# Projection tiles reordered, stack transfers that wait only for what they overwrite, the output bias added under the projection, and a look-ahead that is thin at item changes

## Chip, cores and metric

The kernel runs on the 8 cores of one Trainium2 chip. The metric is the device time in microseconds (us) of the slowest core. All values are float32; a product in full accuracy is made of three TensorE matmuls on a high and a low part of each operand (`triple`).

## What is computed

Two transformer layers on x of shape (2, 2048, 512). Each core computes 512 rows of one batch entry; keys and values are made for all 2048 rows of that entry on each core. The first layer (window attention and feed forward) is the same in both kernels. The change is in the second layer:

```python
h = sln(hidden, w, ...)                       # layer norm, scaled and shifted by the condition
qkv = (h @ Wqkv.T + bqkv).reshape(B, N, 16, 32, 3)
energy = einsum('bhqd,bhkd->bhqk', q, k)      # over all 2048 rows
att = softmax(energy, axis=-1) / D ** 0.5
out = einsum('bhqk,bhkd->bhqd', att, v)
out = out @ Wp.T + bp
h1 = out + hidden
result = sln(h1, w, ...) + h1
```

## The kernel before

Five phases follow one another: `window_attention`, `feed_forward`, `project_qkv`, `full_attention`, `output`. In each, every engine runs a list of instructions written out by hand, and semaphores join them. P = 128 rows, D = 512, C = K = 4, NB = 4 blocks of 512 rows.

**feed_forward** ends with four tiles of x2: DVE multiplies by the gate (L976), POOL adds the residual (L881, `x2_done`), SP stores them to x2 in DRAM (L828, `stored`). Ahead of these stores SP issues `sync_first` of the next phase, which loads the first four tiles of x2 for it.

**project_qkv** makes q for the core's own 512 rows and k and v for all 2048. Its order is the list TILES: 36 tiles of (kind, block b of 512 rows, part n of the 512 features), in the order q0, k0, v0, k1, v1, k2, k3, v2, v3 with four parts each. TensorE runs 12 matmuls per tile (`project`, L72 to L74). ACT evacuates a tile with its bias into `fh` (L1320), DVE makes the low part `fl` (L1379), and SP stores both. `fh` and `fl` are rings of four slots, by the part n. A part is also a head group: groups 0 and 1 go straight into the stacks `qst` and `kst` in SBUF, three transfers of 256 KB per tile (L1261, L1264, semaphores `early.back[g]`, 48 per tile), each into 32 partitions; groups 2 and 3 go to DRAM, two transfers (L1268, `f_stored`). `slot_free` (L1231) makes ACT wait until the slot's last contents are stored. The ones rows of the stacks (L1273) are two transfers with rows of 32 KB.

Beside this the phase normalises the rows of the blocks 1 to 3, twelve tiles t: SP loads (L1244, LOAD), DVE takes statistics (L1360, STATS), POOL makes rstd (L1288), DVE normalises (L1371, NORM), TensorE turns the tile (L1433, TURN), ACT does the affine and the high part (L1331, L1337), POOL the low part (L1294). These steps stand at fixed tile numbers; the turn of t = 2 follows tile 6.

**Lookahead.** The softmax needs the maximum of each row of scores before the exponentials. A look is one matmul of scores (L1093) and one reduction by DVE (L1112). There are 256 looks (4 items of 64) and 4 turns of the maxima (L1086), one list of 260 slots; they are spread over the projection (128 slots, `LOOKS`) and the attention. Three PSUM banks hold looks, so a look waits for the reduction of the third before it. After an item's last look DVE reduces over the blocks (L1118), TensorE turns, DVE splits the result and SP copies it into the stack.

**full_attention** has 4 items (head groups) of 16 tiles kt of 128 keys, 64 tiles in all, called 0 to 63 here. In a tile TensorE makes four scores (L1612), and the values of the tile before (L1633); ACT makes four exponentials into `prob`, a ring of four tiles (L1548). The sums of the exponentials are spread: for the kt in PE_SUMS TensorE sums them (L1617), for the others POOL (L1526) or DVE (L1585) adds the tiles up in `acc`, which is summed once. An exponential waits until the slot of four tiles ago has been used. In the tiles kt = 2, 3, 4 DVE finishes the item before: two reciprocals (L1558) and a product (L1562, `on_done`), and the next item's first sum on TensorE waits for it. `SPLIT_O` and `SPLIT_W`, not touched by the change, put further DVE work at fixed tiles, after the looks of that tile in DVE's order:

```python
SPLIT_O = {(END - 1, 12): 0, (END - 1, 13): 1, (END, 5): 2}   # L1476; tiles 44, 45 and 53
SPLIT_W = (END - 1, 14)                                       # tile 46
```

split_o is L1571 and L1573: o plus a bias, in a high and a low part.

**output** projects by Wp, whose products for three of the four items run in the tiles 52 to 63 of the attention (`tensor_first`). The residual with its bias, `xres`, is loaded at tile 48; POOL adds the bias b_p (L1736, `add_bias`), interleaved with its additions of the last item, and TensorE adds xres to the product with an identity matmul (L1807).

Of the kernel before, what the change touches and what calls it, by code (L numbers as in the profile page):

```python
# [18 lines left out]
F32 = mybir.dt.float32  # L19
# [724 lines left out]
def feed_forward(nc, whole, common, dram, x1, x2, mods, cols, w1, w2, rows, next_w, win, T):  # L744
# [8 lines left out]
    with ExitStack() as stack:  # L753
# [247 lines left out]
        def tensor(pe):  # L1001
# [25 lines left out]
            for b in range(NB):  # L1027
                for c_ in range(J + 1):
# [11 lines left out]
                    gated=(gated_done, K * NB), stored=[(x_, 16 * (K // 2) * NB) for x_ in stored], weights=next_weights)  # L1040
# [131 lines left out]
def project_qkv(nc, whole, common, dram, x2, q_hl, k_hl, ones_d, cols, w, rows, early, looks, bvs, scale, before, ended, T):  # L1172
# [8 lines left out]
    with ExitStack() as stack:  # L1181
# [7 lines left out]
        hf = m.at("hf", [P, 2, C, P], F32, early.qst_at[2])  # L1189
# [22 lines left out]
        V_AT = [i - f for i, f in enumerate(F_AT)]  # L1212

# [6 lines left out]
        LOAD = {NORM_AT[t - RING] + 1: t for t in range(RING, LN_TILES)}  # L1220
# [11 lines left out]
        def slot_free(eng, i):  # L1232

            kind, b, g = TILES[i]
            if kind == "q":
                return
            if g < 2:
                eng.wait_ge(early.back[g], 48 * (b + 1))
            else:
                eng.wait_ge(f_stored[g - 2], 32 * (b + 1))  # L1240

        def load(sp, t):
            wait(sp, xn_done, t - RING + 1)
            sp.dma_start(xw[:, t % RING], x2[(t + K) * P:(t + K + 1) * P, :]).then_inc(x_loaded[t % RING], 16)  # L1244

        def sync_first(sp):

            sp.wait_ge(*before.more["up"])
            for t in range(RING):
                load(sp, t)  # L1250

        def sync(sp):
            def store(i):
# [4 lines left out]
                hi, lo = fh[:, g].bitcast(F32), fl[:, g].bitcast(F32)  # L1258
# [712 lines left out]
```

## Time and profile before

| | us |
|---|---|
| median of 3 runs | 1070.75 (1070.09 to 1071.68) |
| profiled execution, its time | 1073.58 |
| profiled execution, span of the slowest core (7) | 1071.8 |
| spans of the other cores | 1060.8 to 1070.9 |
| TensorE busy on core 7 | 996.1 (93%) |
| DVE, ACT, POOL busy | 657.2, 427.7, 355.7 |

The profile is one execution, taken on the slowest core. Times of a row start at the span's first instruction. Matmuls are pipelined and their ends are modelled, so in TensorE's rows the starts tell the pace: 0.23 us from one matmul of 512 columns to the next at the full granted clock. Projection starts near 691.6, the attention near 841, and the tiles 52 to 63 near 1012.

### The profile page before, as it was taken

Reading aid. Unit: us, or ns where it says so; the run is one execution under the profiler, and the core shown is the slowest. Engines: PE = TensorE matmul, PEld = TensorE weight load, DVE = VectorE, ACT = ScalarE, POOL = GpSimd, SP = SyncE. Lnnn points to the kernel's source line nnn. Section 1 sums busy time; section 2 is a strip of 40 time slices with the busy share of each in tenths; the row PEclk is TensorE's granted clock in tenths of the full one; section 3 lists DMA queues with packets and bytes.
Section 4 is the critical chain, followed back from the end, with each engine's and each line's share of the span. In section 5 each row is a group of like instructions: output and inputs, shape, how many; then the busy total and the mean of one; then the engine's idle time right before and its main releaser. Section 6 shows DMA issues by size and latency. Waiting matters only on the chain.

```text
span 1071.8 us, 13365 instructions; the slowest of 8 cores (1060.8 to 1071.8 us)
## 1 busy us (share of the span) xinstructions
PE 996.1 (93%) x5037; PEld 725.5 (68%) x5037; DVE 657.2 (61%) x914; ACT 427.7 (40%) x1012; POOL 355.7 (33%) x231
## 2 busy tenths in 40 slices
PE   3768999999999999999999999969999999999997
PEld 2546777787887887888788788857878544444343
DVE  5588668778773554233324435436889756566994
ACT  2233334455644431221212132233531566665664
POOL 1463340112201232011202203122210398888791
PEclk9988999999999999999999999989999999999999
DMA  9803110311222801200110141194677307010201
GB/s 257 240 11 108 49 41 33 135 63 50 61 89 87 238 20 40 59 10 11 50 59 10 50 129 39 58 173 100 128 121 148 80 1 147 2 40 1 60 1 40
DMA packets 42954, 81.35 MB, mean 76 GB/s; under 512 B 4202, under 2 KB 4670, under 8 KB 42691
## 3 DMA queue, kind: packets, MB, share of 16 engines
q1 hardware_dynamic: 40772, 76.39, 26.9%
q10 hardware_dynamic: 2118, 4.11, 1.8%
q8 instruction: 40, 0.66, 0.3%
q14 instruction: 24, 0.20, 0.1%
HBM read 57.79 MB, written 14.75 MB: 68 GB/s over the span
## 4 chain that ended last, share of the span: by engine, by line
PE 78%; DVE 9%; SPq 4%; DMA 4%; ACT 3%; issue 2%; POOL 0%; DVEq 0%; ACTq 0%; POOLq 0%
PE psum L72 17%; PE psum L74 17%; PE psum L73 17%; PE psum L1093 6%; PE psum L1633 5%; PE psum L1612 5%; PE psum L1617 2%; PE psum L723 2%; DVE win_pr L582 2%; SPq L312 1%; PE psum L701 1%; PE psum L674 1%; DVE win_xn L463 1%; PE psum L688 1%; DMA all_qst<-qkv_fh 1%
## 5 line engine op out<-in xcount | busy, mean ns | idle before, releaser
L1112 DVE TENSOR_REDUCE all_mx<-psum 128x1 f32<-128x512 f32 x256 | 163.3, 682 | 65.4 <-PE psum L1093 64.9
L1548 ACT ACTIVATE l_prob<-psum 128x512 f32<-128x512 f32 x256 | 133.3, 603 | 77.8 <-PE psum L1612 73.5
L1526 POOL TENSOR_TENSOR l_acc<-l_acc,l_prob 128x2048 f32<-128x2048 f32 x30 | 139.0, 4635 | 17.1 <-ACT l_prob L1548 14.8
L889 ACT ACTIVATE ff_g<-psum,l_cols 128x512 f32<-128x512 f32 x64 | 44.0, 689 | 247.1 <-PE psum L74 247.0
L925 DVE CAST ff_gh<-ff_g 128x512 fp32r<-128x512 f32 x64 | 34.8, 543 | 173.3 <-ACT ff_g L889 170.8
L72 PE MATMUL psum<-win_wqkv_hi,win_hl 128*128 128x512 f32 x192 | 80.9, 421 | 6.6 <-DVE win_hl L543 5.6
L72 PE MATMUL psum<-l_rows_hi,l_w_lo 128*128 128x512 f32 x208 | 83.6, 402 | 0.3 <-DVE l_w_lo L144 0.3
L73 PE MATMUL psum<-l_rows_lo,l_w_hi 128*128 128x512 f32 x208 | 82.0, 394 | 0.0
L74 PE MATMUL psum<-l_rows_hi,l_w_hi 128*128 128x512 f32 x208 | 82.0, 394 | 0.0
L1093 PE MATMUL psum<-all_kst,all_qst 96*128 96x512 f32 x192 | 76.7, 412 | 2.5 <-DMA all_kst<-qkv_fl 1.3
L74 PE MATMUL psum<-win_wqkv_hi,win_hh 128*128 128x512 f32 x192 | 77.4, 403 | 0.0
L73 PE MATMUL psum<-win_wqkv_lo,win_hh 128*128 128x512 f32 x192 | 77.4, 403 | 0.0
L72 PE MATMUL psum<-ff_w_hi,ff_gl 128*128 128x512 f32 x192 | 75.7, 394 | 0.0
L74 PE MATMUL psum<-ff_w_hi,ff_gh 128*128 128x512 f32 x192 | 74.9, 390 | 0.0
L73 PE MATMUL psum<-ff_w_lo,ff_gh 128*128 128x512 f32 x192 | 74.7, 389 | 0.0
L1612 PE MATMUL psum<-all_qst,all_kst 98*128 98x512 f32 x192 | 71.0, 419 | 2.0 <-ACT l_prob L1548 1.9
L1633 PE MATMUL psum<-l_prob,l_v 128*32 128x512 f32 x512 | 68.6, 607 | 1.9 <-ACT l_o L1534 1.7
L359 POOL TENSOR_TENSOR win_var<-win_ss,all_eps 128x1 f32<-128x1 f32 x20 | 5.7, 285 | 194.0 <-ACT win_sq L423 194.0
L429 ACT ACTIVATE win_pr<-psum,win_negmax 128x128 f32<-128x128 f32 x128 | 45.0, 378 | 46.7 <-DVE win_negmax L567 46.7
L1093 PEld LDWEIGHTS psum<-all_kst,all_qst 96*128 96x128 f32 x192 | 36.1, 188 | 30.0 <-DVE all_mx L1112 12.4
L1612 PEld LDWEIGHTS psum<-all_qst,all_kst 98*128 98x128 f32 x192 | 35.1, 188 | 28.8 <-ACT l_prob L1548 20.5
L881 POOL TENSOR_TENSOR ff_xo<-ff_xo,ff_xres 128x512 f32<-128x512 f32 x16 | 20.7, 1322 | 100.2 <-DVE ff_xo L976 100.2
(225 smaller groups left out, 2200.9 us busy)
## 6 DMA issues: line engine op xcount, KB each, us to landing
ff_w_raw<-in_w_ff SPq DMA_DIRECT2D x5, 1024.0 KB, 17.5
win_xw<-in_x SPq DMA_DIRECT2D x16, 256.0 KB, 3.0
win_xres<-in_x SPq DMA_DIRECT2D x16, 256.0 KB, 2.9
x<-win_xo SPq DMA_DIRECT2D x16, 256.0 KB, 2.0
ff_xw<-x SPq DMA_DIRECT2D x16, 256.0 KB, 2.6
ff_xres<-x SPq DMA_DIRECT2D x16, 256.0 KB, 4.5
x<-ff_xo SPq DMA_DIRECT2D x16, 256.0 KB, 2.0
all_kst<-qkv_fh SPq DMA_DIRECT2D x16, 256.0 KB, 6.3
```

Source lines behind the costliest of these rows:

```text
L72: pe.matmul(out, lhs[1], rhs[0], start=start, stop=False)
L73: pe.matmul(out, lhs[0], rhs[1], start=False, stop=False)
L74: return pe.matmul(out, lhs[0], rhs[0], start=False, stop=stop)
L429: e = act.activation(pr[:, h], score(h), ACT.Exp, bias=negmax[:, 4 * (h % 2) + h // 2:4 * (h % 2) + h // 2 + 1], accum_out=sums[:, h:h + 1])
L889: act.activation(g[:, c_ % 2], ps_f[c_ % 2], ACT.Gelu_apprx_tanh, bias=cols[:, COL["b_ff1"] + c_:COL["b_ff1"] + c_ + 1]).then_inc(gelu_don ...
L925: dve.tensor_copy(gh[:, p], g[:, p]).then_inc(gh_done, 1)
L1093: pe.matmul(self.bank(at), qst[0:96, h, t * P:(t + 1) * P], kst[0:96, h, block * D:(block + 1) * D], start=True, stop=True).then_inc(self. ...
L1112: dve.tensor_reduce(self.mx[:, p, col:col + 1], self.bank(at), AX.X, ALU.max).then_inc(self.done, 1)
L1526: pool.tensor_tensor(a, first, prob[:, kt % RING], ALU.add).then_inc(pool_done, 1)
L1548: act.activation(prob[:, kt % RING, h], ps_st[:, count(item, U, HG * kt + h) % BANKS, :], ACT.Exp).then_inc(exp_done, 1)
L1612: pe.matmul(ps_st[:, n % BANKS, :], kst[item % 3][:, h, kt * P:(kt + 1) * P], qst[item % 3][:, h, :], start=True, stop=True).then_inc(scor ...
L1633: mm = pe.matmul(ps_o[HD * h:HD * h + HD, :], v[kt // 8][:, item, kt % 8, HD * h:HD * h + HD], prob[:, kt % RING, h, :], start=kt == 0, st ...
```

## The change

- **Tile order.** q0 is split: parts 0 and 1 of q, parts 0 and 1 of k, parts 2 and 3 of q, the four of v, parts 2 and 3 of k, then as before. The ring slot is now the running number of q and k tiles modulo 4, and `slot_free` looks up what the slot held four such tiles ago. For that tile it waits for the semaphore at 48 (b + 2), which counts q's transfers and those of k up to block b.
- **Stack transfers.** SP doesn't wait for the x2 stores any more before it starts; it waits for POOL's x2 additions (`added`) before tile 1 is stored, and for the x2 stores before the load of t = 8. ACT waits for the stores before it loads kst2. The scratch hf is moved out of qst[2]. The ones rows follow the store of tile 8.
- **Bias.** b_p is loaded with the first x tiles. The core's own four tiles of x2 are loaded again at steps 18 to 21, POOL adds the bias at steps 21 to 24, and SP stores them to a new DRAM tensor x2b at steps 23 to 26; xres is loaded from there and POOL adds nothing in the attention.
- **Look-ahead.** PER_TILE replaces three slots per tile: 4 slots in the tiles 3, 7, 11, 15, 38 and 40, one in 18 to 20 and 34 to 36, three elsewhere, and the list ends with tile 45 (before: tile 43).
- **Last item.** TensorE sums kt 6, 9, 12, 14, 15 (before 11, 13, 14, 15), DVE adds 2 and 3 (one addition, before six), POOL the other nine (eight additions, before four). TensorE takes DVE's sum at kt 10 and POOL's at kt 15.

```diff
-        hf = m.at("hf", [P, 2, C, P], F32, early.qst_at[2])
+        hf = m.at("hf", [P, 2, C, P], F32, at + 14 * D * 4)
+        bp = m.at("bp", [P, D], F32, early.gap_at + 256)
...
-        GROUPS = [("q", 0), ("k", 0), ("v", 0), ("k", 1), ("v", 1), ("k", 2), ("k", 3), ("v", 2), ("v", 3)]
-        TILES = [(kind, b, n) for kind, b in GROUPS for n in range(C)]
+        bp_loaded, own_done, own_stored = s("bp_loaded"), s("own_done"), s("own_stored")
+        GROUPS = [("q", 0, (0, 1)), ("k", 0, (0, 1)), ("q", 0, (2, 3)), ("v", 0, range(C)), ("k", 0, (2, 3))] + [
+            (kind, b, range(C)) for kind, b in (("k", 1), ("v", 1), ("k", 2), ("k", 3), ("v", 2), ("v", 3))]
+        TILES = [(kind, b, n) for kind, b, part in GROUPS for n in part]
+        FIRST = {kind: next(i for i, tile in enumerate(TILES) if tile[0] == kind) for kind in "qkv"}
         F_AT = [sum(kind != "v" for kind, _, _ in TILES[:i]) for i in range(len(TILES))]
         V_AT = [i - f for i, f in enumerate(F_AT)]
...
+        OWN = range(LN_TILES, LN_TILES + K)
+        LOAD = {NORM_AT[t - RING] + 1: t for t in range(RING, LN_TILES + K)}
+        BIAS = {step + 3: t for step, t in LOAD.items() if t in OWN}
+        STORE = {step + 5: t for step, t in LOAD.items() if t in OWN}
...
-            kind, b, g = TILES[i]
-            if kind == "q":
+            if F_AT[i] < RING:
                 return
+            kind, b, g = F_TILES[F_AT[i] - RING]
             if g < 2:
-                eng.wait_ge(early.back[g], 48 * (b + 1))
+                eng.wait_ge(early.back[g], 48 * (b + 2))
             else:
-                eng.wait_ge(f_stored[g - 2], 32 * (b + 1))
+                eng.wait_ge(f_stored[g - 2], 32 * (b + 2))
...
-            sp.dma_start(xw[:, t % RING], x2[(t + K) * P:(t + K + 1) * P, :]).then_inc(x_loaded[t % RING], 16)
+            at = (t + K) * P % T
+            sp.dma_start(xw[:, t % RING], x2[at:at + P, :]).then_inc(x_loaded[t % RING], 16)
...
+            sp.dma_start(bp[:], dram["b_p"].partition_broadcast(P)).then_inc(bp_loaded, 16)
...
-                hi, lo = fh[:, g].bitcast(F32), fl[:, g].bitcast(F32)
+                slot = F_AT[i] % RING
+                hi, lo = fh[:, slot].bitcast(F32), fl[:, slot].bitcast(F32)
...
-            for sem, count in before.more["stored"]:
-                sp.wait_ge(sem, count)
-            for g in range(2):
-                sp.dma_start(kst[g][3 * HD:3 * HD + 2].bitcast(F32).rearrange("o h t -> o (h t)"), ones_d).then_inc(early.ones_back[0], 16)
             for i in range(len(TILES)):
+                if i == 1:
+                    sp.wait_ge(*before.more["added"])
                 if i in LOAD:
+                    if LOAD[i] == 2 * K:
+                        for sem, count in before.more["stored"]:
+                            sp.wait_ge(sem, count)
                     load(sp, LOAD[i])
                 store(i)
+                if i in STORE:
+                    t = STORE[i]
+                    wait(sp, own_done, t - LN_TILES + 1)
+                    sp.dma_start(x2b[(t - LN_TILES) * P:(t - LN_TILES + 1) * P, :], xw[:, t % RING]).then_inc(own_stored, 16)
+                if i == 2 * C:
+                    for g in range(2):
+                        sp.dma_start(kst[g][3 * HD:3 * HD + 2].bitcast(F32).rearrange("o h t -> o (h t)"), ones_d).then_inc(early.ones_back[0], 16)
...
+                if i in BIAS:
+                    t = BIAS[i]
+                    if t == LN_TILES:
+                        pool.wait_ge(bp_loaded, 16)
+                    pool.wait_ge(x_loaded[t % RING], 16 * (t // RING + 1))
+                    pool.tensor_tensor(xw[:, t % RING], xw[:, t % RING], bp[:], ALU.add).then_inc(own_done, 1)
                 if i == 5:
                     pool.wait_ge(fl_done, 1)
-                    pool.wait_ge(early.back[0], 48)
+                    pool.wait_ge(early.back[0], 96)
...
-                if t == 0:
-                    for sem, count in before.more["stored"]:
-                        act.wait_ge(sem, count)
...
+                    act.wait_ge(own_stored, 16 * K)
+                    for sem, count in before.more["stored"]:
+                        act.wait_ge(sem, count)
                     early.load_qk(act, 2, q_hl, k_hl)
...
-    FIRST_LOOK, LOOKS = before.more["looked"], 3
-    LOOK_AT = [min(FIRST_LOOK + LOOKS * n, len(looks.slots)) for n in range(KT * ITEMS + 1)]
-    assert LOOK_AT[KT * END - 3] == len(looks.slots)
-    PE_SUMS = [(4, 6, 9, 12, 15)] * END + [(11, 13, 14, 15)]
-    DVE_SUMS = [()] * END + [(2, 3, 5, 7, 8, 10, 12)]
+    PER_TILE = ([3, 3, 3, 4] * 4 + [3, 3, 1, 1, 1] + [3] * 11 + [3, 3, 1, 1, 1] + [3, 4, 3, 4, 3, 3, 3, 3, 3])
+    LOOK_AT = [before.more["looked"]]
+    for n in range(KT * ITEMS):
+        LOOK_AT.append(LOOK_AT[n] + (PER_TILE[n] if n < len(PER_TILE) else 0))
+    assert LOOK_AT[-1] == len(looks.slots)
+    PE_SUMS = [(4, 6, 9, 12, 15)] * END + [(6, 9, 12, 14, 15)]
+    DVE_SUMS = [()] * END + [(2, 3)]
...
-    POOL_END = KT - 2
+    POOL_END, DVE_END = KT - 1, 10
...
-                    if item == END and kt > mine[1]:
-                        beside(pool)
...
-                if item == END and kt == KT - 1:
+                if item == END and kt == DVE_END:
                     wait(pe, dve_done, DVE_OPS)
...
-        bp = m.at("bp", [P, D], F32, at + 12 * row)
...
-                sp.dma_start(xres[:, t], x2[t * P:(t + 1) * P, :]).then_inc(xres_loaded[t], 16)
+                sp.dma_start(xres[:, t], x2b[t * P:(t + 1) * P, :]).then_inc(xres_loaded[t], 16)
...
-        def add_bias(pool):
-            t = next(added, None)
-            if t is not None:
-                if t == 0:
-                    pool.wait_ge(const_loaded, 48)
-                pool.wait_ge(xres_loaded[t], 16)
-                pool.tensor_tensor(xres[:, t], xres[:, t], bp[:], ALU.add).then_inc(xres_done, 1)
         def gpsimd(pool):
-            for t in range(N):
-                add_bias(pool)
+            pool.wait_ge(*before.more["scores"])
...
-                wait(pe, xres_done, t + 1)
+                pe.wait_ge(xres_loaded[t], 16)
```

## Rows read from the trace of the kernel before

**Rows 1.** Page, part 1: busy time, share of the span, instructions of each engine.
```profile
PE 996.1 (93%) x5037; PEld 725.5 (68%) x5037; DVE 657.2 (61%) x914; ACT 427.7 (40%) x1012; POOL 355.7 (33%) x231
```

**Rows 2.** Timeline, TensorE, 719 to 722: start, us, instruction, idle before and releaser.
```profile
720.28 1.11 PE L1433 MATMUL psum<-all_ident,qkv_xn 128*128 128x128 f32 x4 [8.47 <-DVE qkv_xn L1371]
```

**Rows 3.** Waits of TensorE, 640 to 780: in total, times, longest.
```profile
PE psum L1093 <- DMA all_kst<-qkv_fl: 1.3, 1, 1.3
```

**Rows 4.** Windows, attention tiles: length, busy and instructions per engine, granted clock, DMA share, GB/s.
```profile
906.77:913.85 7.08, 5.70 (x25) 1.94 (x23) 3.49 (x7) 2.18 (x5) 5.23 (x2) 0.76 0.47 98
962.26:967.66 5.40, 4.02 (x24) 1.67 (x23) 3.47 (x7) 2.17 (x5) 5.26 (x2) 1.00 0.00 0
926.34:930.10 3.76, 3.76 (x24) 1.66 (x23) 1.88 (x4) 2.06 (x5) 3.76 (x1) 1.00 0.03 9
983.89:987.72 3.83, 2.94 (x16) 1.16 (x15) 2.33 (x6) 2.39 (x5) 3.56 (x2) 1.00 0.00 0
...
993.66:996.34 2.68, 2.46 (x14) 0.83 (x12) 2.65 (x3) 2.08 (x5) 1.94 (x2) 1.00 0.00 0
987.72:990.14 2.42, 2.20 (x14) 0.83 (x12) 2.35 (x4) 1.61 (x4) 2.28 (x2) 1.00 0.03 6
977.23:980.13 2.90, 2.90 (x17) 1.40 (x15) 1.88 (x4) 2.06 (x5) 2.76 (x2) 1.00 0.00 0
```

**Rows 5.** Waits of ACT, 985 to 1055.
```profile
ACT l_prob L1548 <- DVE l_acc L1585: 4.0, 2, 2.1
```

**Rows 6.** Chain that ended last, 685 to 735: start, us, what.
```profile
701.86 12.78 DMA all_qst<-qkv_fh
```

**Rows 7.** Timeline, SP's queue, 698 to 706.
```profile
697.75 0.32 SPq L828 DMA_DIRECT2D x<-ff_xo  x1
...
700.50 0.70 SPq L1261 DMA_DIRECT2D all_qst<-qkv_fh  x1
```

**Rows 8.** Line L1264, 783 to 785: its three transfers of one tile.
```profile
DMA to landing us min/median/max: 4.3/5.8/7.3
```

**Rows 9.** Windows of 2 us in the projection, columns as in rows 4.
```profile
708.00:710.00 2.00, 2.00 (x10) 1.66 (x9) 0.00 (x0) 0.00 (x0) 0.00 (x0) 1.00 1.08 129
716.00:718.00 2.00, 0.00 (x0) 0.00 (x0) 0.20 (x1) 1.97 (x5) 0.45 (x1) 0.50 1.05 399
```

**Rows 10.** Window of projection tile 7, the one after the wait.
```profile
721.05:725.79 4.74, 4.74 (x14) 3.74 (x13) 1.29 (x2) 2.14 (x5) 1.26 (x2) 0.57 1.05 141
```

**Rows 11.** Timeline, POOL, 1015 to 1032: one bias addition.
```profile
1020.42 1.48 POOL L1736 TENSOR_TENSOR out_xres<-out_xres,out_bp 128x512 f32<-128x512 f32 x1
```

**Rows 12.** Timeline, DVE, at the first item change: looks, then a reciprocal.
```profile
903.34 1.82 DVE L1112 TENSOR_REDUCE all_mx<-psum 128x1 f32<-128x512 f32 x3
905.07 1.76 DVE L1558 RECIPROCAL psum<-psum 128x256 f32<-128x256 f32 x1
```

**Rows 13.** Timelines of DVE and of POOL behind the last look, tiles 43 to 45.
```profile
988.20 1.42 DVE L1571 TENSOR_SCALAR l_o_hi<-l_o,all_bvs 128x512 fp32r<-128x512 f32 x1
989.65 4.95 DVE L1573 SCALAR_TENSOR_TENSOR l_o_lo<-l_o,all_bvs,l_o_hi 128x512 fp32r<-128x512 f32 x1
994.52 0.47 DVE L1571 TENSOR_SCALAR l_o_hi<-l_o,all_bvs 128x512 fp32r<-128x512 f32 x1
...
984.78 9.27 POOL L1526 TENSOR_TENSOR l_acc<-l_acc,l_prob 128x2048 f32<-128x2048 f32 x2 [0.27 <-ACT l_prob L1548]
```

**Rows 14.** Windows of the tiles 53, 57 and 60; POOL's additions in the last item.
```profile
1014.74:1017.57 2.83, 2.83 (x16) 1.40 (x15) 2.72 (x3) 2.07 (x5) 1.70 (x1) 1.00 0.00 0
1026.02:1030.31 4.29, 3.25 (x16) 1.28 (x15) 4.19 (x2) 2.19 (x5) 4.16 (x2) 1.00 0.01 4
1036.06:1040.19 4.13, 4.10 (x25) 1.55 (x23) 4.03 (x2) 2.19 (x5) 4.13 (x3) 1.00 0.00 0
...
1015.87 4.59 POOL L1526 TENSOR_TENSOR l_acc<-l_acc,l_prob 128x2048 f32<-128x2048 f32 x1 [3.62 <-ACT l_prob L1548]
1031.32 5.47 POOL L1526 TENSOR_TENSOR l_acc<-l_acc,l_prob 128x2048 f32<-128x2048 f32 x1 [1.14 <-ACT l_prob L1548]
```

More of the change, by code:

```diff
@@ L1169, in load_qk, with project_qkv @@
                               k_hl[part, rows, b * D:(b + 1) * D].rearrange("(d h) t -> d h t", d=HD)).then_inc(loaded[b], 16)
-def project_qkv(nc, whole, common, dram, x2, q_hl, k_hl, ones_d, cols, w, rows, early, looks, bvs, scale, before, ended, T):
+def project_qkv(nc, whole, common, dram, x2, x2b, q_hl, k_hl, ones_d, cols, w, rows, early, looks, bvs, scale, before, ended, T):
     NB = T // D
@@ L1378, in rest @@
                 wait(dve, fh_done, F_AT[i] + 1)
-                dve.scalar_tensor_tensor(fl[:, n], ps_p[:, i % PBANKS, :], cols[:, bias:bias + 1], fh[:, n].bitcast(F32),
+                slot = F_AT[i] % RING
+                dve.scalar_tensor_tensor(fl[:, slot], ps_p[:, i % PBANKS, :], cols[:, bias:bias + 1], fh[:, slot].bitcast(F32),
                                          ALU.add, ALU.subtract).then_inc(fl_done, 1)
@@ L1401, in project @@
                 hi, lo = rows[b % 2].parts
+                if i == 0:
+                    pe.wait_ge(*before.more["rows"])
+                if i == FIRST[kind]:
+                    before.more["weights"].wait_split(pe, "qkv".index(kind))
                 if n == 0:
-                    if i == 0:
-                        pe.wait_ge(*before.more["rows"])
-                    if b == 0:
-                        before.more["weights"].wait_split(pe, "qkv".index(kind))
                     wait(pe, hl_done, K * b)
@@ L1511, in sync, with gpsimd @@
             beside(sp)
-        def gpsimd(pool, beside):
+        def gpsimd(pool):
             pool.wait_ge(*before.more["cleared"])
@@ L1645, in tensor @@
                 a, b = LOOK_AT[n], LOOK_AT[n + 1]
-                cut = [min(a + k, b) for k in range(LOOKS)] + [b]
+                cut = [min(a + k, b) for k in range(3)] + [b]
                 old, old_kt = (item, kt - 1) if kt > 0 else (item - 1, KT - 1)
@@ L1676, in full_attention, with output @@
         return Phase(sync, gpsimd, scalar, vector, tensor, more)
-def output(nc, whole, common, dram, o, oh, ol, bvs, early, x2, out, mods, w, out_stored, before, T):
+def output(nc, whole, common, dram, o, oh, ol, bvs, early, x2b, out, mods, w, out_stored, before, T):
     N = T // P
@@ L1866, in build @@
             ff = feed_forward(nc, whole, common, dram, x1, x2, mods, cols, w1, w2, rows, next_w, win, T)
-            qkv = project_qkv(nc, whole, common, dram, x2, q_hl, k_hl, ones_d, cols, next_w, rows, early, looks, bvs, scale, ff,
+            qkv = project_qkv(nc, whole, common, dram, x2, x2b, q_hl, k_hl, ones_d, cols, next_w, rows, early, looks, bvs, scale, ff,
                               win.more["sems"], T)
@@ L1875, in build @@
         att = full_attention(nc, whole, common, dram, q_hl, k_hl, o, oh, ol, prob, acc, wp, scale, bvs, early, looks, qkv, T)
-        last = output(nc, whole, common, dram, o, oh, ol, bvs, early, x2, out, mods, wp, out_stored, att, ROWS)
+        last = output(nc, whole, common, dram, o, oh, ol, bvs, early, x2b, out, mods, wp, out_stored, att, ROWS)
         block = whole.enter_context(nc.Block())
@@ L1889, in _ @@
         def _(pool):
-            for phase in (win, ff, qkv):
+            for phase in (win, ff, qkv, att, last):
                 phase.gpsimd(pool)
-            att.gpsimd(pool, beside=last.more["first"]["gpsimd"])
-            last.gpsimd(pool)
         @block.scalar
```

18 lines of the change are left out of this document (9 added, 9 removed).

## The prediction

> **What bounds the kernel now.** I read the page first: TensorE is busy for 93% of the span, more than any other engine [rows 1], so an edit counts only where TensorE waits, runs at the lower clock, or gets or loses matmuls. Then I read who TensorE waited for, stretch by stretch, and laid tile lengths side by side, since a longer tile with the same matmuls is the price of a wait. All times are core 7's, the slowest. The change touches three places. One is the start of the second-layer projection, where TensorE stands for 8.47 us before the third turn [rows 2] and 1.3 us before the first look [rows 3]. The second is the item changes of the attention, where two tiles of equal work take 7.08 and 5.40 us against 3.76 [rows 4]. The third is the last item, where ACT waits for DVE's additions [rows 5].
>
> **Why TensorE stands in the projection.** Four f tiles (q or k) fit the ring fh/fl. The fifth may be evacuated only when its slot has been copied into the stacks, three transfers of 256 KB each. Before, the fifth is k0 of head group 0 and waits for q's three. Their third was issued at 701.86 and landed 12.78 us later, at 714.64 [rows 6]. TensorE goes on at 720.28 [rows 2], 5.64 us later: in that time ACT evacuates and does the affine, POOL subtracts and makes rstd, and DVE normalises. None of these steps is changed, so I keep 5.64.
>
> **What the new order does to that wait.** SP no longer waits for the x2 stores to land and no longer sends the ones rows first. Its last x2 store is issued at 697.75 and takes 0.32, so q group 0 can be issued at 698.1 and not at 700.50, 2.4 us earlier [rows 7]. But the fifth f tile is now q2. Slot 0 held q0, and slot_free asks for back[0] at 96: q's 48 and also the 48 of k0 group 0. One queue carries them in order: three transfers of q0, three of q1, one load of xw, then three of k0. So nine stack transfers and a load have to land where three did.
>
> For the rate I take three stack transfers with an empty queue, issued 0.6 us apart, which land after 4.3, 5.8 and 7.3 us [rows 8]: 4.3 for the first, and 0.6 + 1.5 = 2.1 for each one behind it. The 2 us stretches agree: 129 GB/s while stacks are moved gives 2.0 us for 256 KB; 399 GB/s while ordinary rows move gives 0.66 for the load [rows 9]. New landing: 698.1 + 4.3 + 8 x 2.1 + 0.7 = 719.9, say 719.6 with the 2.0. (By this pace q0 alone would have landed at 700.5 + 4.3 + 4.2 = 709.0 before; the other 5.6 us I put down to the ones rows sent just ahead, and they now follow at tile 8.) The wait ends 719.6 - 714.6 = 5.0 us later. Given back are the 1.3 us before the first look, since k0 has then landed long before. Net +3.7. Bounds: if transfers to different partitions overlap and only k0's own three count, they land 7.3 us after an issue near 703.3 (q1's three and the load are issued from 700.7 on, 0.6 to 0.7 each), before 711, for a gain of about 4 and the 1.3; if the first of each group again takes 4.3 and not 2.1, two times 2.2 more, +8. I take the row with the same shape of transfer.
>
> Here a rule can be weighed against the rows. A transfer into 32 partitions runs at 129 GB/s in this trace [rows 9]. The Trainium skill, SBUF — State Buffer, section "Door 1: The DMA port swizzle", says that 32 partitions reach half of the memory's ports, good for some 218 GB/s; by that figure, as an estimate, a stack transfer takes 1.2 us, k0 lands near 712.7, and the stage would come out 3 us faster instead of 3.7 slower; that is rival 1 below.
>
> The lower clock after the stand is in both kernels: the tile behind the stand takes 4.74 us at a granted 0.57 [rows 10], so much of it at 1.2 GHz. I take the same loss (0 change, bounds -1 to +2). The `added` wait on SP costs nothing: POOL's last x2 addition is what the last store waited for anyway, and behind the wait stand only store(1) and what follows. From tile 12 on the order is as before. POOL gets the four bias additions at steps 21 to 24, 1.48 us for one where DVE leaves it alone [rows 11], when its rows are done and its queue is otherwise free; SP gets four loads and four stores, 0.66 us of the queue each, hidden by 3.8 us of matmuls per tile (bounds 0 to +1: the look at k3 starts soon after its rows land).
>
> **The item changes.** In the tiles kt 2 to 4 DVE does three looks of 0.61 us and a reciprocal of 1.76 us [rows 12] in 2.90 us of TensorE's time; the two reciprocals put it 1.4 us behind, the product comes on top, so sums(4) in tile 21 waits for on_done. With one look in each of the three tiles DVE has 0.61 + 1.76 = 2.4 in a tile of 2.68 [rows 4], and the product is done in time. Both long tiles should come down to 3.76: 7.08 - 3.76 = 3.3 (half of it lower clock, 0.76 granted [rows 4]) and 5.40 - 3.76 = 1.6. Gain 4.9 (bounds 3.3 to 6.6, by how often the clock is lost at them).
>
> Looks are moved, not removed. Six tiles have four looks, +0.23 each; six have one, -0.22 each (2.90 against 2.68 [rows 4]); the last six looks and the turn go into tiles 44 and 45, which had none: 2.90 - 2.42 = +0.5 [rows 4], and +0.2. Net +0.7.
>
> **The new stall.** Before, the last looks and the turn are in tile 43 and DVE starts split_o(0) after them, when nothing waits for it. PER_TILE puts three looks in tile 44, then comes split_o(0) in DVE's order, then the two last looks and the turn of tile 45. The split is short by itself: 0.47 us for L1571 when POOL is between two additions. But L1571 issued at 988.20 took 1.42, and L1573 took 4.95; both ended 0.2 to 0.6 us after the end of one of POOL's two additions, which began at 984.78 and took 9.27 [rows 13]. POOL and DVE don't read SBUF together here. In the new order DVE comes to the split about 0.8 us into tile 45, when the last look of tile 44 is reduced. POOL's two additions of kt 10 and 11 start 0.9 us into tile 43, which began at 983.89 [rows 4, 13]; tiles 43 and 44 are then 2.9 each, so they end 4.4 us into tile 45. Then L1571 and L1573 end (5.3), two looks (6.6), the maximum over the blocks (6.85), and TensorE may turn at 7.0. It comes there at 3.3 (2.9 for a tile up to its third look slot, less score 3, plus 0.86 for the sums). Stall 3.7, against 3.83 - 2.90 = 0.93 before in tile 43 [rows 4]: +2.8. Tile 21, which lost less, was granted 0.76 and took 7.08 - 5.40 = 1.7 more than tile 37 at full clock [rows 4], so I add 1.5 (bounds 0 and 3.3). Who waits behind: score 3, ACT's fourth exponential and POOL's next addition, which is why POOL can't block L1573 too. Bounds of the whole: 0 (DVE gets in first) to 8 (blocked twice). Sum +4.3.
>
> The Trainium skill, SBUF — State Buffer, section "Who interferes with whom", says that DVE with two SBUF inputs and GpSimd shut each other out for a whole instruction, whichever issues first. By that rule a split issued during an addition always waits for its end, and rival 2 below has no chance; the rows [rows 13] agree, in two cases.
>
> **The last item.** Six DVE additions become one, POOL has eight and not four, and TensorE takes one more tile by matmuls (+0.86, 3.76 against 2.90 [rows 4]). Gone are 4.29 - 2.83 = 1.5 in tile 57 and 4.13 - 2.83 - 0.86 = 0.45 in tile 60 [rows 14], both waits of ACT for DVE. Net -1.0. The cover: POOL's chain of seven additions after kt 1 begins at 1015.87, 3.9 us into tile 52 [rows 14], and takes 7 x 4.64 (half of 9.27), so it ends 36.4 us in. TensorE asks for it in tile 63: eleven tiles of 2.83, four sums of 0.86, 0.5 for the xres pieces and 2.3 within the tile, 37.4 us in. Should the additions take 5.1, between 4.59 and the 5.47 of one beside DVE [rows 14], it is 2 to 3 us late.
>
> **Sum.** +3.7 projection, -4.9 item changes, +0.7 looks moved, +4.3 new stall, -1.0 last item: +2.8. The profiled execution took 1073.58 us, 2.8 over the median 1070.75 of the runs; it would become 1076.4. On the other cores the gain at the item changes is between 3.3 and 6.6, so I take +2.5 for the slowest: 1073.3 as the median.
>
> **Rivals.** (1) The queue moves stacks faster than I take it to. The wait ends no later than before if k0 lands by 714.6, that is at (714.6 - 702.4 - 0.7) / 8 = 1.4 us per transfer; then the 3.7 is 0 or a gain of the 1.3: 1069.6. For it: ordinary rows take 0.66 [rows 9]. Against it: the landings 2.1 apart with nothing else in the queue [rows 8]. (2) This is the one on the other side: DVE's split gets in before POOL's addition of kt 11, so tile 45 has no stall. It turns on the order of two instructions: if DVE reaches L1571 when POOL is between additions, the 4.3 falls away: 1069.0. For it: L1571 took 0.47 once; against it: POOL's pair leaves no gap of more than 0.2 us. (3) Both: 1065.3. (4) POOL's chain in the last item is late by 3: 1076.3. It decides from 4.8 us per addition; an addition took 4.59 alone and 5.47 beside DVE's [rows 14], and DVE has next to nothing left there. (5) The change doesn't do what it says: the thin tiles are still too full and sums(4) still waits: no gain of 4.9, 1078.
>
> **How the numbers follow.** Forecast 0.50, its own range 1071 to 1076; rival 1 0.15; rival 2 0.15; rival 3 0.08; rival 4 0.09; rival 5 0.03. The range 1067.5 to 1077 leaves out rival 3, rival 5 and the edges. Within 0.2% (what a measurement of this kernel can tell from no change) is 1068.6 to 1072.9. Slower: 0.33 of the forecast and rivals 4 and 5, 0.45. Same: 0.16 of the forecast, 0.10 and 0.09 of rivals 1 and 2, 0.35. Faster: the rest, 0.20.
>
> **What would show it.** Right: a stand of 13 to 14 us before the third turn, and no wait for a DMA before the first look; tiles 21 and 37 at 3.8; a wait of 3 to 4 us before the fourth turn of the maxima, with L1571 or L1573 long on DVE just ahead; no wait of ACT for DVE in the last item. Wrong: a third turn within 9 us, or a short split. The forecast falls if either stall is under 2 us.

## The result, and the profile after

The changed kernel takes 1076.08 us (median of 9 runs), the kernel before beside it 1071.79 (9 runs): a ratio of 1.0041, 95% interval 1.0028 to 1.0055, so 4.4 us slower by the ratio. The ratios here and below are of fast runs alone: in a slow state, which the chip falls into whatever the kernel, three of the nine runs of each took 1094 us or more. The forecast was 2.5 us slower, 1073.3, with a range from 1067.5 to 1077.0. The change itself cost 1.9 us more than forecast (4.4 against 2.5); the rest of the distance from 1073.3 to 1076.08 is that the kernel before was itself slower in these runs than in the three of the prediction.

First, tile starts laid side by side, as means over all eight cores from the traces (before, after, in us). Rows of core 7 follow, since the rows ahead of the prediction are core 7's.

```
stretch                              before   after   change   forecast
projection tiles 6 to 11              34.2     39.15    +4.9     +3.7
projection tiles 12 to 35             98.0     98.0      0        0
attention tiles 0 to 15               48.8     49.5     +0.7     +0.9 (4 x 0.23)
attention tiles 16 to 42              93.6     87.9     -5.7     -5.8 (-4.9 - 6 x 0.22 + 2 x 0.23)
attention tiles 43 to 47              15.1     20.2     +5.1     +5.0 (4.3 + 0.5 + 0.2)
attention tiles 48 to 51              12.9     12.9      0        0
attention tile 52 to the end          59.85    59.1     -0.75    -1.0
```

The page of the changed kernel, part 1, to be held against [rows 1]; the page is that of the slowest core, here core 1:
```profile
PE 999.0 (93%) x5045; PEld 727.2 (68%) x5045; DVE 634.9 (59%) x909; ACT 428.2 (40%) x1012; POOL 366.7 (34%) x235
```
Against core 7 of the kernel before, DVE has 22 us less to do, POOL 11 more, and the share of TensorE is the same: none of that tells where the time went.

Waits of TensorE from 640 to 780 us (line waited for: us in total, times, longest), to be held against [rows 2, 3]:
```profile
PE psum L1460 <- DVE qkv_xn L1397: 14.7, 1, 14.7
```
One wait where there were two. It was 8.47 us; the 1.3 us before the first look are gone. The chain that ended last says what it hangs on (start, us, what), as [rows 6] did:
```profile
699.25 0.60 SPq L1273
699.89 0.59 SPq L1254
700.52 0.55 SPq L1276
701.11 0.59 SPq L1276
701.74 16.38 DMA all_kst<-qkv_fl
718.21 0.69 ACT qkv_fh L1347
...
723.76 1.11 PE psum L1460 x4
```
The waited-for transfer is k0's third (`all_kst`), where before it was one of q's. From its landing at 718.12 to TensorE's turn it is 5.64 us, the same as before. The queue of SP (start, us, instruction, count), against [rows 7], and the landings of the six q transfers (L1273) and of k0's three (L1276) behind their issues, against [rows 8]:
```profile
693.79 1.57 SPq L828 DMA_DIRECT2D x<-ff_xo  x2
695.40 0.70 SPq L1273 DMA_DIRECT2D all_qst<-qkv_fh  x1
```
```profile
DMA to landing us min/median/max: 4.5/7.7/11.0
...
DMA to landing us min/median/max: 12.8/15.0/16.4
```
Issued one behind the other from 695.40 to 701.74, they land at 699.9 (4.5 behind the first issue), then 2.1 apart (the sixth 1.9) until 710.2 (11.0 behind the issue of 699.25), and k0's at 713.3 (12.8 behind 700.52), 716.2 and 718.1 (16.4 behind 701.74). Windows (length, PE, PEld, DVE, ACT, POOL busy, granted clock, DMA share, GB/s) of the queue at work and of the projection tile behind the stand, against [rows 9, 10]:
```profile
724.53:729.52 4.99, 4.99 (x14) 3.94 (x13) 0.63 (x1) 2.42 (x6) 1.48 (x3) 0.53 0.46 161
699.00:701.00 2.00, 2.00 (x11) 1.63 (x10) 0.00 (x0) 1.51 (x4) 0.88 (x1) 1.00 1.06 124
```

The attention: windows of tiles 21, 37, 45 and 46, same columns, against [rows 4]:
```profile
908.67:912.66 3.99, 3.99 (x24) 1.66 (x23) 1.18 (x2) 2.30 (x5) 3.85 (x2) 1.00 0.97 205
960.13:964.12 3.99, 3.99 (x25) 1.66 (x23) 1.19 (x2) 2.30 (x5) 3.85 (x2) 1.00 0.00 0
986.59:994.24 7.65, 4.04 (x25) 1.63 (x24) 7.03 (x8) 2.39 (x5) 4.38 (x1) 0.85 0.00 0
994.24:998.11 3.87, 3.87 (x14) 1.36 (x12) 3.80 (x5) 1.76 (x4) 2.96 (x1) 0.50 0.02 4
```
The two long tiles of the item changes are gone; a new one stands at tile 45, and the tile behind it runs at half the granted clock, 1.2 GHz, which costs 1.2 us against the 2.67 of a like tile. On two cores, 0 and 1, and core 1 is the slowest, the lower clock lasts one tile more: tile 47 takes 4.07 us at a granted 0.50 on core 1, and 2.57 on core 7. The timelines of DVE and of POOL there (start, us, instruction), and the wait of TensorE that they end in, against [rows 13]:
```profile
986.08 1.29 DVE L1113 TENSOR_REDUCE all_mx<-psum 128x1 f32<-128x512 f32 x2 [1.01 <-PE psum L1094]
987.28 3.97 DVE L1598 TENSOR_SCALAR l_o_hi<-l_o,all_bvs 128x512 fp32r<-128x512 f32 x1
991.29 0.75 DVE L1600 SCALAR_TENSOR_TENSOR l_o_lo<-l_o,all_bvs,l_o_hi 128x512 fp32r<-128x512 f32 x1
991.96 1.28 DVE L1113 TENSOR_REDUCE all_mx<-psum 128x1 f32<-128x512 f32 x2
993.27 0.22 DVE L1119 TENSOR_REDUCE all_m<-all_mx 128x16 f32<-128x64 f32 x1
...
994.57 0.47 DVE L1598 TENSOR_SCALAR l_o_hi<-l_o,all_bvs 128x512 fp32r<-128x512 f32 x1
```
```profile
981.68 9.29 POOL L1555 TENSOR_TENSOR l_acc<-l_acc,l_prob 128x2048 f32<-128x2048 f32 x2 [0.46 <-ACT l_prob L1575]
```
```profile
PE psum L1087 <- DVE all_m L1119: 3.6, 1, 3.6
```
L1598, which takes 0.47 us with POOL idle, is issued at 987.28 and ends at 991.25, 0.28 us after POOL's pair of additions (981.68 + 9.29 = 990.97). The last two looks and the maximum over the blocks come behind it, and TensorE stands for them.

In the last item ACT no longer waits for DVE, as [rows 5] had it; TensorE waits for POOL once (waits, 1010 to 1056, and POOL's last additions):
```profile
PE psum L1644 <- POOL l_acc L1555: 0.3, 1, 0.3
```
```profile
1017.53 19.04 POOL L1555 TENSOR_TENSOR l_acc<-l_acc,l_prob 128x2048 f32<-128x2048 f32 x4 [4.37 <-ACT l_prob L1575]
1037.02 9.28 POOL L1555 TENSOR_TENSOR l_acc<-l_acc,l_prob 128x2048 f32<-128x2048 f32 x2 [0.45 <-ACT l_prob L1575]
1046.49 4.57 POOL L1555 TENSOR_TENSOR l_acc<-l_acc,l_prob 128x2048 f32<-128x2048 f32 x1 [0.20 <-ACT l_prob L1575]
```

### The profile page after: what moved, and what is told of

Its sections match the earlier page's. It is cut to its first block, busy times and chain, and to the rows that moved or that the text cites. A ratio compares the mean times of both kernels' runs of the same rounds, so it can differ in the third digit from the quotient of the medians.

```text
span 1074.3 us, 13388 instructions; the slowest of 8 cores (1065.5 to 1074.3 us)
## 1 busy us (share of the span) xinstructions
PE 999.0 (93%) x5045; PEld 727.2 (68%) x5045; DVE 634.9 (59%) x909; ACT 428.2 (40%) x1012; POOL 366.7 (34%) x235
## 4 chain that ended last, share of the span: by engine, by line
PE 81%; DVE 7%; SPq 4%; DMA 3%; ACT 3%; issue 1%; POOL 1%; DVEq 0%; POOLq 0%; ACTq 0%
PE psum L72 18%; PE psum L73 17%; PE psum L74 17%; PE psum L1094 6%; PE psum L1639 6%; PE psum L1660 6%; PE psum L1644 2%; PE psum L723 2%; DVE win_pr L582 2%; DMA all_kst<-qkv_fl 2%; PE psum L701 1%; SPq L312 1%; PE psum L674 1%; PE psum L688 1%; DVE win_xn L463 1%
## 5 line engine op out<-in xcount | busy, mean ns | idle before, releaser
L1555 POOL TENSOR_TENSOR l_acc<-l_acc,l_prob 128x2048 f32<-128x2048 f32 x34 | 157.3, 4626 | 16.0 <-ACT l_prob L1575 12.5
L925 DVE CAST ff_gh<-ff_g 128x512 fp32r<-128x512 f32 x64 | 34.8, 543 | 173.3 <-ACT ff_g L889 170.8
L1639 PEld LDWEIGHTS psum<-all_qst,all_kst 98*128 98x128 f32 x192 | 34.8, 189 | 29.0 <-ACT l_prob L1575 20.7
L870 POOL TENSOR_TENSOR ff_var<-ff_ss,all_eps 128x1 f32<-128x1 f32 x12 | 5.5, 462 | 142.6 <-ACT ff_xn L910 142.6
## 6 DMA issues: line engine op xcount, KB each, us to landing
ff_w_raw<-in_w_ff SPq DMA_DIRECT2D x5, 1024.0 KB, 16.4
```

The source lines that it names most:

```text
L925: dve.tensor_copy(gh[:, p], g[:, p]).then_inc(gh_done, 1)
L1555: pool.tensor_tensor(a, first, prob[:, kt % RING], ALU.add).then_inc(pool_done, 1)
L1639: pe.matmul(ps_st[:, n % BANKS, :], kst[item % 3][:, h, kt * P:(kt + 1) * P], qst[item % 3][:, h, :], start=True, stop=True).then_inc(scor ...
```

## The experiments

The theory: two stalls outweigh what the change gains. One is the count of 96, by which the fifth f tile waits for nine transfers instead of three. The other is the place of the last looks behind the split of item 0, which POOL shuts out. The rivals: for the first, the new order as such fills the one queue, whatever a tile's count is; for the second, at tile 45, the looks alone are too many for DVE.

**The old order of tiles.** All else as in the changed kernel; q2 is no longer a ring reuse before k0, and k0 waits for q's 48 alone.
```diff
-        GROUPS = [("q", 0, (0, 1)), ("k", 0, (0, 1)), ("q", 0, (2, 3)), ("v", 0, range(C)), ("k", 0, (2, 3))] + [
-            (kind, b, range(C)) for kind, b in (("k", 1), ("v", 1), ("k", 2), ("k", 3), ("v", 2), ("v", 3))]
+        GROUPS = [(kind, b, range(C)) for kind, b in (("q", 0), ("k", 0), ("v", 0), ("k", 1), ("v", 1), ("k", 2), ("k", 3), ("v", 2), ("v", 3))]
...
-                eng.wait_ge(early.back[g], 48 * (b + 2))
+                eng.wait_ge(early.back[g], 48 * (b + 1 + (kind == "k")))
...
-                    pool.wait_ge(early.back[0], 96)
+                    pool.wait_ge(early.back[0], 48)
```


> The changed kernel with the old order of projection tiles (q0 and k0 whole, one after the other) and with slot_free waiting for 48 of back[0] where the slot held q. Everything else of the change stays: no wait for the x2 stores, the ones rows at tile 8, the bias, the looks, the last item. Theory (the fifth q or k tile waits for nine stack transfers instead of three): with three, q0 has landed some 8.5 us after its first issue, about when tile 4 is ready to be evacuated, so TensorE's stand of 14.7 us before the third turn shrinks to under 2 us and the tile behind it runs at the full clock; the kernel comes out 13 to 16 us below the changed one, so 9 to 12 us faster than the one before (ratio 0.989 to 0.992). Rival (the stand comes from the one queue being full, whatever tile is fifth): later tiles wait in the same way and the stand is spread but stays over 8 us; within 5 us of the changed kernel.

Measured: 1072.68 us, ratio to the kernel before 0.9996 (0.998 to 1.0012), some 5 us under the changed kernel. The stand before the third turn fell to 0.6 us, as expected, and another took its place. Waits of TensorE on core 7, 640 to 780, and the chain:
```profile
PE psum L1094 <- DMA all_kst<-qkv_fl: 8.4, 1, 8.4
PE psum L1094 <- DVE all_mx L1113: 0.9, 1, 0.9
PE psum L1459 <- DVE qkv_xn L1396: 0.6, 1, 0.6
```
```profile
708.08 15.13 DMA all_kst<-qkv_fl
723.25 0.79 PE psum L1094
```
The first look needs k0 in the stack, and with the old order k0 is projected two tiles later and issued at 708.08. Tiles 6 to 11 take 33.0 us (mean), 6.1 under the changed kernel and only 1.2 under the one before. So the expectation (13 to 16 us) missed by 8 us or more: the stand was taken away and the 8.4 us of the first look weren't counted. The total, and a wait that is still over 8 us, are what the rival had forecast, that the queue itself is full; the next run tells the two apart. The stage has two limits, the ring slot and k0's landing, and the later one sets its end.

**The new order, with semaphores of its own for q.** SP's order and every transfer stay; q2 waits for q0's 48 alone.
```diff
+        self.q_back = [mem.sem(f"q{n}_back") for n in range(2)]
...
-                eng.wait_ge(early.back[g], 48 * (b + 2))
+                if kind == "q":
+                    eng.wait_ge(early.q_back[g], 48)
+                else:
+                    eng.wait_ge(early.back[g], 48 * (b + 1))
...
-                    pool.wait_ge(early.back[0], 96)
+                    pool.wait_ge(early.q_back[0], 48)
```
(The load of the bias row and a one-off signal of ACT share semaphores with others, to make room.)

> The changed kernel with its new tile order, but q's stack transfers count on semaphores of their own, so the evacuation of q2 waits for q0 alone and not for k0 of the same group. The queue carries exactly the same transfers in the same order. Theory (it is the count of 96 that makes q2 wait, not the order as such): the stand falls from 14.7 to under 2 us, as in the kernel with the old order, 13 to 16 us below the changed kernel. Rival (the new order itself fills the queue too early): the stand stays above 8 us, since xw loads and q1 stand in the same queue.

Measured: 1066.64 us, ratio 0.9944 (0.9915 to 0.9973). Tiles 6 to 11 take 29.35 us against 39.15: the count alone costs 9.8 us, with the same transfers in the same order, so the full queue is not the whole of it. k0 lands no earlier; what changes is who waits for it. It is the look in tile 8 and no longer the turn ahead of tile 7, so TensorE does the turn, tile 7 and three matmuls of tile 8 meanwhile, at full clock, and goes on 0.1 us behind the landing, where the turn had 5.64 us of ACT, POOL and DVE between. It stands 4.4 us for k0, not 14.7. The expectation was under 2 us and 13 to 16 us in all; 10.4 came, since the first look was again left out of it. Waits of TensorE on core 7, 640 to 780, and the chain:
```profile
PE psum L1094 <- DMA all_kst<-qkv_fl: 4.4, 1, 4.4
...
PE psum L1464 <- DVE qkv_xn L1401: 0.7, 1, 0.7
```
```profile
703.05 16.36 DMA all_kst<-qkv_fl
719.55 0.77 PE psum L1094
```
The landing comes 16.36 us behind the issue, against 16.38 in the changed kernel. Against the old order, the new one by itself is worth 33.0 - 29.35 = 3.7 us: it brings k0 forward, and the shared count throws that away.

**The looks end in tile 43.** Changed kernel; the same thin tiles, twelve with four looks, none in tiles 44 and 45.
```diff
-    PER_TILE = ([3, 3, 3, 4] * 4 + [3, 3, 1, 1, 1] + [3] * 11 + [3, 3, 1, 1, 1] + [3, 4, 3, 4, 3, 3, 3, 3, 3])
+    PER_TILE = [1 if n in (18, 19, 20, 34, 35, 36) else 4 if n in (3, 7, 11, 15, 22, 24, 26, 28, 30, 38, 40, 42) else 3 for n in range(44)]
```


> The changed kernel with a look-ahead that is as thin at the item changes, but has twelve tiles with four looks and ends in tile 43, ahead of split_o in DVE's order. Theory (the split stands between the looks and is long because POOL holds it up): the wait of 3.6 us before the last turn in tile 45 goes, 0.9 us of wait is back in tile 43, tiles 43 to 47 take 15 to 16 us and not 20 to 21.4; 4 to 5.5 us below the changed kernel, within 0.1% of the one before. Rival (the wait before the turn comes from DVE being behind with looks at the end of the item): the wait is as long in tile 43, no gain over 1 us.

Measured: 1072.93 us, ratio 1.0001 (0.9987 to 1.0014), 4.3 under the changed kernel. Tiles 43 to 47 take 15.1 us on every core, as before the change, and tiles 16 to 42 1.1 more, for the five looks and the turn that moved there (the prediction once counts six looks). The wait for the maxima is 0.9 (core 6, the slowest of that profile):
```profile
PE psum L1087 <- DVE all_m L1119: 0.9, 1, 0.9
```

**POOL idle at the split.** Changed kernel, looks where it has them; kt 11 of item 2 (tile 43) is summed by TensorE's matmuls and not by POOL, so that POOL has no addition when DVE comes to the split.
```diff
-    PE_SUMS = [(4, 6, 9, 12, 15)] * END + [(6, 9, 12, 14, 15)]
+    PE_SUMS = [(4, 6, 9, 12, 15)] * 2 + [(4, 6, 9, 11, 12, 15), (6, 9, 12, 14, 15)]
```


> The changed kernel with kt 11 of the third item summed by TensorE as well, so POOL has no addition between kt 10 and kt 13 and is idle when DVE reaches split_o(0). DVE's order is as in the changed kernel. Theory (DVE and POOL shut each other out): L1571 and L1573 (L1584 and L1586 by the changed kernel's numbering, or near) take 0.5 and 0.7 us, the wait before the last turn falls from 3.6 to under 1 us, tile 45 from 7 to 9 us to about 4, tile 44 is 0.86 longer by the sums; net 2 to 4.5 us below the changed kernel. Rival (order alone: the split's own work is what looks wait for): the wait stays above 2.5 us and the sums make the kernel 0.9 slower.

Measured: 1073.04 us in a single run, so its total bears little; the stages do. Tiles 43 to 47 take 16.4 us on all eight cores against 19.5 to 21.4, with 0.86 for the added sums in it. DVE's timeline and POOL's, core 7:
```profile
981.03 1.29 DVE L1113 TENSOR_REDUCE all_mx<-psum 128x1 f32<-128x512 f32 x2 [1.88 <-PE psum L1094]
982.24 0.48 DVE L1598 TENSOR_SCALAR l_o_hi<-l_o,all_bvs 128x512 fp32r<-128x512 f32 x1
...
987.22 5.01 DVE L1600 SCALAR_TENSOR_TENSOR l_o_lo<-l_o,all_bvs,l_o_hi 128x512 fp32r<-128x512 f32 x1
```
```profile
975.76 4.58 POOL L1555 TENSOR_TENSOR l_acc<-l_acc,l_prob 128x2048 f32<-128x2048 f32 x1 [0.45 <-ACT l_prob L1575]
987.11 4.57 POOL L1555 TENSOR_TENSOR l_acc<-l_acc,l_prob 128x2048 f32<-128x2048 f32 x1 [6.76 <-ACT l_prob L1575]
```
The same split, behind the same looks, takes 0.48 us: POOL had ended at 980.34. Five microseconds on, L1600 is issued 0.11 us into an addition and ends at 992.23, 0.55 after it (987.11 + 4.57 = 991.68). So it is POOL, not the number of looks, that makes the stall. The Trainium skill, SBUF — State Buffer, section "Who interferes with whom", states such a lock: GpSimd shares a pair of SBUF ports with DVE, and DVE needs it for an instruction with two SBUF inputs (as L1600) or in a two-port mode, which a `tensor_scalar` (as L1598) can enter. The trace agrees, with 5.01 us for L1600 and, in the changed kernel, 3.97 for L1598, which take 0.75 and 0.47 with POOL idle.

**The ones rows, in the kernel before.** They are sent behind store(8), not ahead of everything.
```diff
-            for g in range(2):
-                sp.dma_start(kst[g][3 * HD:3 * HD + 2].bitcast(F32).rearrange("o h t -> o (h t)"), ones_d).then_inc(early.ones_back[0], 16)
...
+                if i == 2 * C:
+                    for g in range(2):
+                        sp.dma_start(kst[g][3 * HD:3 * HD + 2].bitcast(F32).rearrange("o h t -> o (h t)"), ones_d).then_inc(early.ones_back[0], 16)
```


> The kernel before, with the ones rows of the stacks sent behind store(8) and not ahead of everything. In the prediction 5.6 us of the landing of q of head group 0 (12.78 us behind its last issue) were put down to these rows. If that is so, q's last transfer lands 7 to 8 us behind its issue, the stand before the third turn falls from 8.5 us to about 3, and k0 of head group 0 lands earlier too; TensorE then comes to the first look earlier, and either k0 is there (total 4 to 5 us under the kernel before) or, as in the run with the old order, the wait for k0 ahead of the first look takes its place (total within 2 us of the kernel before). Rival: the ones rows cost nothing and the landing comes from the transfers themselves: stand 8.5 us as before, total equal.

Measured: 1073.54 us, ratio 1.0 (0.9988 to 1.0013). Chain and waits on core 7:
```profile
698.13 7.30 DMA all_qst<-qkv_fh
...
708.28 15.24 DMA all_kst<-qkv_fl
```
```profile
PE psum L1093 <- DMA all_kst<-qkv_fl: 6.8, 1, 6.8
PE psum L1434 <- DVE qkv_xn L1372: 2.3, 1, 2.3
```
q's third transfer lands 7.30 us behind its issue and not 12.78 [rows 6]: the 5.5 us are the ones rows', as the prediction had it. They fall on this one transfer: on core 7 the other five of q0 and q1 land 1.3 to 1.6 us sooner behind their issues than in the kernel before, and before, q0's third landed after two of q1's that were issued behind it. The stand fell from 8.5 to 2.3, and the first look's wait rose from 1.3 to 6.8; nothing is gained, as k0's third transfer lands only 1.3 us sooner after the start of the projection (34.9 against 36.3). Two of the eight cores (2 and 3) also lost 3.9 and 2.1 us in the last eight projection tiles, where on core 2 TensorE waited 2.1 us for ACT's `l_v`; ACT was behind with issuing the loads of kst2 (L1168), two of which took 1.77 and 2.39 us, against 0.62 each in the kernel before. Why these took longer stays open, and the slowest core of the profile (3) was one of the two. The stage itself, tiles 6 to 11, took 34.8 us against 34.2.

**Both stalls taken out.** Semaphores for q and looks that end in tile 43, together.

> The two edits of the earlier runs in one kernel: q's transfers on semaphores of their own, and the list of looks ending in tile 43. Theory: the two stalls are far apart and don't feed each other, so their gains add: 1075.1 less about 9 and less about 4, near 1062, ratio to the kernel before 0.989 to 0.991. Rival: the gains overlap on the slowest core (through POOL's or ACT's backlog), so it is no better than q's semaphores alone, 0.994.

Measured: 1062.98 us (4 runs), ratio 0.9903 (0.9877 to 0.9928). From 1.0041 that is 1.38%, 14.8 us, where the two alone gave 0.97% and 0.40%: they add up, and the stages show the same lengths as apart (29.4 and 15.1 us).

**And the first look one tile later.** The run before it, with
```diff
-        LOOKS = [0] * 8 + [4] * 20 + [6] * 8
+        LOOKS = [0] * 9 + [4] * 17 + [6] * 10
```


> The same as the run before it, but the first look stands in projection tile 9 and not 8, so that k0 of head group 0 has 3.8 us more to land; the looks are caught up later, 4 in 17 tiles and 6 in the last 10. Theory: of the 4.4 us wait before the first look about 3.5 go, and DVE takes 6 looks in a tile at 3.8 us of matmuls, so the total is about 3 us under the run before it (1059). Rival: the two more tiles with 6 looks make DVE the bound there (6 x 0.61 = 3.7 us besides an evacuation share), and give 1 to 3 us back: equal to the run before it.

Measured: 1057.9 us (4 runs), ratio 0.9861 (0.9836 to 0.9886): faster than both kernels, 14.9 us under the kernel before. Tiles 6 to 11 go from 29.4 to 23.1 us (means over the cores), and the tiles with two looks more cost 1.0. Of the 6.3 us some 3.5 are waits (the 4.6 ahead of the first look are gone, smaller ones of 1.1 have come), 0.9 are the four looks that tile 8 no longer holds (given back in the 1.0 later), and the last 1.9 are what the lower clock behind the stand had cost: the granted clock of this stretch was 0.88 to 0.94 and is 1.00. What is left of waits there, on core 7:
```profile
PE psum L1464 <- DVE qkv_xn L1401: 1.5, 2, 0.9
PE psum L1094 <- DVE all_mx L1113: 0.9, 1, 0.9
```
The expectation was 3 us and it gave 5: the lower clock behind the stand had been left out of it.

**The thin tiles alone, in the kernel before.** Its look-ahead list is replaced by the one of the third run, and nothing else is changed.

> The kernel before with nothing but the look-ahead list (three tiles with one look at each item change, twelve with four, end in tile 43 as before). Theory: the long tiles at both item changes come down to about 4.0 us, with no stall at the split, for 4 to 5 us over all cores: ratio 0.9955 to 0.9965. The prediction's figure for this part by itself was -4.9 +0.7 = -4.2. Rival: the gain at item changes is only had beside the rest of the change, and little or nothing comes: ratio over 0.999.

Measured: 1068.74 us, ratio 0.9963 (0.9947 to 0.9979), 4.0 us faster. Tiles 21 and 37 of core 7 (windows, columns as above):
```profile
905.47:909.46 3.99, 3.99 (x24) 1.66 (x23) 1.18 (x2) 2.30 (x5) 3.85 (x2) 1.00 1.05 217
957.80:961.81 4.01, 4.01 (x25) 1.66 (x23) 1.21 (x2) 2.31 (x5) 3.87 (x2) 1.00 0.00 0
```
They take what they take in the changed kernel, so this part works by itself. With its list ending in tile 43 this part is worth its time; as it stood in the change, ending in tile 45, what it gained in tiles 16 to 42 (5.7 us) went again in tiles 0 to 15 (0.7) and 43 to 47 (5.1).

The loads and stores of a core's own rows and the bias additions weren't tried alone: tiles 12 to 35, where they are, have the same length before and after to 0.1 us.

## Why the prediction held, and where its terms were off

**Projection, +3.7 forecast, +4.9 measured.** The mechanism is the one foreseen. SP issues q0 0.36 us behind its last x2 store (forecast 0.35); the wait is for k0's third transfer; 5.64 us pass from its landing to the turn; the 1.3 us of the first look are given back (tiles 7 to 11 take 22.12 us before and 20.80 after); the ones rows had cost 5.5 (forecast 5.6). The term that was mis-sized is the landing: 21.5 us behind the first issue (719.6 - 698.1) by the prediction, 718.1 - 695.4 = 22.7 measured. The first transfer took 4.5 and not 4.3, the next five 2.08 each and not 2.1, the load with k0's first 3.1 and not 2.8, and k0's last two 4.8 and not 4.2; and the prediction took 719.6 where its own sum gave 719.9. So the wait ended 6.2 us later (8.47 to 14.67), not 5.0. The measured value lies between the value taken and the upper bound of +8. Rival 1, a faster queue, falls: it needed 1.4 us per transfer. The figure of the Trainium skill, SBUF — State Buffer, section "Door 1: The DMA port swizzle", 218 GB/s for 32 partitions, doesn't carry over to this queue: 124 GB/s stand in the window at 699, and none of the nine landings came less than 1.9 us behind the one before it. Here the measurement decides.

**Item changes, -4.9 forecast.** Tiles 21 and 37 came down by 3.1 and 1.4 to 3.99, not 3.76; the two thin tiles with sums (18 and 34) gave 0.47 each and not 0.22. With the thin and the four-look tiles in them, tiles 16 to 42 changed by -5.95 on core 7 (forecast -5.8). A part of the missing 0.23 is ACT's: in tile 21 the second score starts 0.39 us behind the look ahead of it, when ACT's exponential has freed its bank, where in the like tile of before it is 0.24. The rest stays open. The gain was put between 3.3 and 6.6 for the other cores; their two long tiles came down by 2.8 to 6.0.

**New stall, +4.3 forecast with +0.7 for looks moved into tiles 44 and 45 = +5.0; +4.8 on core 7, +5.1 over all cores.** By the prediction's clock of tile 45, POOL's pair would end 4.4 us into it, the turn come at 7.0 and the wait be 3.7; measured are 4.38, 993.64 - 986.59 = 7.05, and 3.6. One step in it missed: L1571 and L1573 (now L1598 and L1600) were foreseen to end at 5.3, and ended at 5.4, but the share for the lower clock, 1.5, came as 1.2 in the tile behind the stall on core 7, and as 2.6 in two tiles on cores 0 and 1; over the cores tiles 43 to 47 run from 19.5 to 21.4. Rival 2, the split getting in before POOL, didn't happen, and the run with POOL idle shows what it would have been worth, 3.8 us in this stage (20.2 to 16.4) with the added sums in it. With it the change would have come out about even. The rule that the prediction leaned on was for two SBUF inputs; L1598, a `tensor_scalar`, has one besides its column of scalars and was held up all the same, for 3.97 us.

**Last item, -1.0 forecast, -0.75 measured.** Tile 57 gave 1.46 (4.29 to 2.83). POOL's chain was to end 36.4 us after the start of tile 52, and TensorE to ask for it at 37.4. It ended at 37.5 (1046.49 + 4.57 - 1013.60), since four of its additions took 4.76 and not 4.64, with 0.65 of gaps between groups; TensorE waited 0.3. The cover of 1.0 us was thus used up entirely, but rival 4's 3 us didn't come. Rival 5 falls with tiles 21 and 37.

**The sum.** Core 7 went from 380.15 to 383.78 us between its first projection tile and its end: +4.9 +0.7 -5.95 +4.8 -0.75 = +3.7 (3.63 before rounding), where the prediction summed +2.8 and then took +2.5 for the slowest core. That last step was a guess about the other cores and pointed the wrong way: the mean over cores is +4.3, with +0.5 on core 6 and +7.5 on core 0, so that one core's profile gave the size of the change only roughly. The chance for slower, 0.45, was the largest of the three, but the forecast itself stood at the edge of no change; the missing 1.2 us of the landing moved it clear of that edge.

The prediction saw that the count of 96 takes in the landing that the first look needs, and gave the look's 1.3 us back for it. It costed the stand against the kernel before (+5.0) and not against what the order could have given: with q's own count TensorE stands for k0 one tile later, and for 4.4 us.

## What to carry to other kernels

A semaphore shared by transfers of two kinds makes a reuse of a slot wait for the sum of both; when the order of the work is changed, list for each wait which transfers its count now stands for, and give the kinds their own. A stage can have two limits behind one queue: before taking a stand away, work out when the next waiter's transfer lands, since twice here the second wait took much of it back (old order: 14.1 us of stand gone, 8.4 of a new wait; ones rows late: 6.2 gone, 5.5 more ahead of the first look). Place a short DVE instruction that TensorE will hang on where POOL is between two of its long additions, or put the urgent work ahead of it in DVE's order.

## What the runs showed of the hardware

In the changed kernel, transfers of 256 KB from one place in SBUF to another landed in their order of issue, most of them 2.1 us apart: nine took 18.3 us from the first landing to the last, with one load among them. Two transfers of two 32 KB rows each, 128 KB together, delayed one of the six such transfers queued behind them by 5.5 us (12.78 against 7.30 us behind its issue) and the others by 1.3 to 1.6, so that they no longer landed in order. A stand of 3.6 us was followed by a tile at a granted 0.50 (3.87 us for 2.67), on two cores by two such tiles, while the waits of 0.9 in the run with POOL idle and in the run with looks that end in tile 43 were followed by full clock (2.41 for tile 46 in the former, 2.42 for tile 44 in the latter).
